# Expert tiles of two 128-slot halves with their own experts, weights brought in twelve parts, and a re-searched instruction order

## The diff under test

Five things are changed together.

- Tiles: a tile is now two halves of 128 slots, and each half has its own start and its own expert. The number of tiles falls from 27 and 19 to 24 and 16. A half is loaded by its own DMA. A gu block is twelve matmuls of 128 columns instead of six of 256.
- Weights: the gate and up matrices come in twelve parts of 512 columns, part n after item n // 2 + 1 has left b1, through a staging area of three parts in `hid`; each is scaled and split on its own. The second attention's buffers no longer wait for them.
- The scheduler: durations, hand-over times (now by pair of engines) and the drain between matmul modes have new values, and a table `EARLY` adds an offset to the priority of each kind of instruction.
- PSUM: tiles of the first part may take only banks 4 to 6.
- The wait for the down-projection matrix is at its first use.

```diff
-TILE = 2 * P
+TILE = P
-N_TILE = [(2 * (e - s) * S + NX * (TILE - 1)) // TILE for s, e in PARTS]
+N_TILE = [-(-((2 * (e - s) * S + NX * (TILE - 1)) // TILE) // 2) for s, e in PARTS]
+N_PART, N_STAGE, PART = 12, 3, 512
+TILES_FROM = 4
...
-HOP = {"pe": 0.25, "act": 0.08, "dve": 0.08, "pool": 0.08, "sp": 2.4}
+HOP = {"pe": (0.15, 0.21, 0.21, 0.235, 0.34), "act": (0.145, 0.034, 0.033, 0.275, 0.2), "dve": (0.147, 0.034, 0.0, 0.086, 0.03),
+       "pool": (0.146, 0.034, 0.105, 0.1, 0.03), "sp": (2.2, 2.0, 2.0, 2.2, 0.1)}
...
+EARLY = {"f1.centre": 1, "f1.ss": -93, "f1.root.n": 762, "f1.xn": -1328, "f1.turn": -7042, "f1.aff": 157, "f1.qk": -93, "f1.hi": 228,
...
         def line(key):
             if key[0] == "moe":
-                return (3 if key[1] < N_PIECES else 2, -way[key], rank[key])
-            return (1 if key[1] else 0, -way[key], rank[key])
+                behind = 3 if key[1] < N_PIECES else 2
+            else:
+                behind = 3 if key[0] == "w" and key[2] != "v2" else 1 if key[1] else 0
+            return (round(1000.0 * behind - way[key] - (EARLY.get(kind(key), 0.0) if self.ops[key][0] else 0.0), 6), rank[key])
...
-        stage = sb("stage", [P, 2 * NX * HID])
-        wgu = stage[:, :].rearrange("p (k n) -> p k n", k=2)
+        stage = sb("stage", [P, 5 * 1024])
+        staged = hid[:, :, :, :].rearrange("p k c s -> p (k c s)").rearrange("p (n m) -> p n m", n=N_STAGE)
...
         def pe_tiles(eng):
...
-                    x_hi, x_lo = xT_t[:, done % 2, 0, :], xT_t[:, done % 2, 1, :]
-                    block = bass.ds(cols[done % 2] + c * P, P)
-                    for w in range(2):
-                        dst = bank[:, w * S:(w + 1) * S]
-                        eng.matmul(dst, wgu_hi[:, w, block], x_hi, start=True, stop=False)
-                        eng.matmul(dst, wgu_hi[:, w, block], x_lo, start=False, stop=False)
-                        ins = eng.matmul(dst, wgu_lo[:, w, block], x_hi, start=False, stop=True)
+                    for t in range(2):
+                        x_hi, x_lo = [xT_t[:, done % 2, k, t * P:(t + 1) * P] for k in range(2)]
+                        block = bass.ds(cols[done % 2][t] + c * P, P)
+                        for w in range(2):
+                            dst = bank[:, w * S + t * P:w * S + (t + 1) * P]
+                            eng.matmul(dst, wgu_hi[:, w, block], x_hi, start=True, stop=False)
+                            eng.matmul(dst, wgu_hi[:, w, block], x_lo, start=False, stop=False)
+                            ins = eng.matmul(dst, wgu_lo[:, w, block], x_hi, start=False, stop=True)
...
-        def act_moe_weights(eng):
-            for k in range(2):
-                yield PLACE["w", 0, "scale%d" % k]
-                eng.wait_ge(s_moew, 32)
-                eng.wait_ge(s_w2, 16 * N_W2)
-                eng.activation(wgu[:, k, :], wgu[:, k, :], ACT.Copy, scale=gains[:, 1:2]).then_inc(su["scaled"], 1)
+        def act_weights(eng):
+            for n in range(N_PART):
+                yield PLACE["w", n, "scale"]
+                eng.wait_ge(s_moew[n % N_STAGE], 16 * (n // N_STAGE + 1))
...
+                eng.activation(staged[:, n % N_STAGE, :], staged[:, n % N_STAGE, :], ACT.Copy, scale=gains[:, 1:2]).then_inc(su["scaled"], 1)
...
+        def pool_weights(eng):
+            for n in range(N_PART):
+                k, cols = part_of_weights(n)
+                yield PLACE["w", n, "hi"]
+                eng.wait_ge(su["scaled"], n + 1)
+                eng.tensor_copy(wgu_hi[:, k, cols], staged[:, n % N_STAGE, :]).then_inc(su["wsplit"], 1)
+                yield PLACE["w", n, "lo"]
+                eng.wait_ge(su["wsplit"], 2 * n + 1)
+                eng.tensor_tensor(wgu_lo[:, k, cols], staged[:, n % N_STAGE, :], wgu_hi[:, k, cols], ALU.subtract).then_inc(su["wsplit"], 1)
...
         def sp_weights(eng):
-            yield 0.0
-            eng.dma_start(wgu[:, 0, :], wg_in).then_inc(s_moew, 16)
-            eng.dma_start(wgu[:, 1, :], wu_in).then_inc(s_moew, 16)
+            for n in range(N_PART):
+                k, cols = part_of_weights(n)
+                yield PLACE["w", n, "load"]
+                eng.wait_ge(x1_done, n // 2 + 2)
+                if n >= N_STAGE:
+                    eng.wait_ge(su["wsplit"], 2 * (n - N_STAGE + 1))
+                eng.dma_start(staged[:, n % N_STAGE, :], (wg_in, wu_in)[k][:, cols]).then_inc(s_moew[n % N_STAGE], 16)
...
-                    eng.dma_start(x_t[:, done % N_X, :, :].bitcast(F32), slot_rows[g][bass.ds(first, TILE), :].rearrange("(t p) c -> p t c", p=P)) \
-                       .then_inc(s_xt[done % N_X], 16)
+                    for t in range(2):
+                        eng.dma_start(x_t[:, done % N_X, t, :].bitcast(F32), slot_rows[g][bass.ds(first[t], TILE), :]).then_inc(s_xt[done % N_X], 16)
```

More of the change, by code:

```diff
@@ L22 @@
 HC = HID // P
-TILE = 2 * P
+TILE = P
 PARTS = ((0, 10), (10, 16))
-N_TILE = [(2 * (e - s) * S + NX * (TILE - 1)) // TILE for s, e in PARTS]
+N_TILE = [-(-((2 * (e - s) * S + NX * (TILE - 1)) // TILE) // 2) for s, e in PARTS]
 N_X, N_G, N_R, N_O = 3, 3, 4, 3
 LOAD = 8
-N_WORD = [-(-n // LOAD) for n in N_TILE]
+N_WORD = [-(-2 * n // LOAD) for n in N_TILE]
 T_MAX = LOAD * max(N_WORD)
+N_PART, N_STAGE, PART = 12, 3, 512
 NBUCKET, MAXDIST = 32, 128
@@ L100, with kind, banks_for @@
 SPARE = 1
+TILES_FROM = 4
 CHAIN = ("f1", "c1", "b1", "f2", "c2", "b2", "h")
-HOP = {"pe": 0.25, "act": 0.08, "dve": 0.08, "pool": 0.08, "sp": 2.4}
-GAP = {"pe": 0.0, "act": -0.09, "dve": -0.08, "pool": 0.05, "sp": 0.1}
+ENGINES = ("pe", "act", "dve", "pool", "sp")
+HOP = {"pe": (0.15, 0.21, 0.21, 0.235, 0.34), "act": (0.145, 0.034, 0.033, 0.275, 0.2), "dve": (0.147, 0.034, 0.0, 0.086, 0.03),
+       "pool": (0.146, 0.034, 0.105, 0.1, 0.03), "sp": (2.2, 2.0, 2.0, 2.2, 0.1)}
+GAP = {"pe": 0.0, "act": -0.11, "dve": -0.083, "pool": 0.05, "sp": 0.1}
 BUSY, WINDOW, WARM = 0.6, 3.42, 0.215
 SHORT = {"var": 0.2, "rank": 0.13}
-LANDS = 2.6
+LANDS = 2.75
+DRAIN = 0.11
+EARLY = {"f1.centre": 1, "f1.ss": -93, "f1.root.n": 762, "f1.xn": -1328, "f1.turn": -7042, "f1.aff": 157, "f1.qk": -93, "f1.hi": 228,
[6 rows of a table added]
+         "b2.var.r": 2287, "b2.v.r": -217, "b2.root.r": 253, "h.tok": -1142, "h.rows": -12, "h.top": 30, "h.twice": -48, "h.gap": -88,
+         "h.both": -455, "h.comb": -128, "h.resid": -16, "h.rank": -906, "h.slot": 323, "h.scatter": 554, "x.load+": 356,
[8 rows of a table added]
+         "h.tok+": 1, "h.rows+": -15, "h.top+": -22, "h.twice+": 787, "h.gap+": -5, "h.both+": -72, "h.comb+": -73, "h.resid+": -6,
+         "h.kept+": -5, "h.rank+": -387, "h.slot+": 24, "h.scatter+": -105, "w.load": -140, "w.scale": 105, "w.hi": 81, "tr.sp": -15,
+         "tr.pe": -10, "tr.to": 2582, "tr.act": 219, "gu.pe": 64, "gu.act": -922, "dn.pe": -401, "dn.act": 505, "tr.sp+": 64,
+         "tr.pe+": 1, "tr.to+": -2, "tr.act+": -46, "gu.act+": 14, "dn.pe+": 2866, "dn.act+": -1, "dn.back+": 144, "fi.resid": 100,
+         "fi.load": 276, "fi.pe": 10, "fi.out": -48, "fi.sp": 9}
+def kind(key):
+    name = key[2].rstrip("0123456789")
+    name = {"k": "q", "row.k": "row.q"}.get(name, name)
+    if key[0] == "moe":
+        of, g, n, _ = PIECES[key[1]]
+        late = g == 0 and 2 * n >= N_TILE[0]
+        return of + "." + name + "+" * late
+    return key[0] + "." + name + "+" * (key[0] != "w" and key[1] > PARTS[0][1])
 def rowwise(key):
     return next((n for n in ("scatter", "back") if key[2][0:-1] == n), None) if key[0] in ("h", "moe") else None
+def banks_for(key):
+    first_part = key[0] == "moe" and key[1] < N_PIECES and PIECES[key[1]][1] == 0
+    return BANKS[TILES_FROM:] if first_part else BANKS
 def each(bank):
@@ L140, in rows @@
         job = "f%d" % a
-        again = self.op((job, i, "again"), "act", 0.7, [(job, i, "hi")])
-        for n, us in (("k", 2.1), ("q", 1.05)):
-            self.op((job, i, n), "pe", 0.5, [last, again] + ([("c%d" % a, i - 2, "end"), ("c%d" % a, i - 2, "clear")] if i > 1 else []),
+        again = self.op((job, i, "again"), "act", 0.72, [(job, i, "hi")])
+        for n, us in (("k", 2.3), ("q", 1.035)):
+            self.op((job, i, n), "pe", 0.445, [last, again] + ([("c%d" % a, i - 2, "end"), ("c%d" % a, i - 2, "clear")] if i > 1 else []),
                     ONE)
@@ L153, in f1 @@
             self.op(("x", i, "load"), "sp", 0.4, [("b1", i - 3, "x1")])
-        last = self.op(("f1", i, "centre"), "pe", 0.54, ([("x", i, "load")] if i > 2 else []) + ([("f1", i - 1, "xn")] if i else []), ONE)
-        last = self.chain("f1", i, last, ("ss", "dve", 0.75), ("root.n1", "pool", 0.95))
+        last = self.op(("f1", i, "centre"), "pe", 0.547, ([("x", i, "load")] if i > 2 else [("w", 0, "x")]) + ([("f1", i - 1, "xn")] if i else []), ONE)
+        last = self.chain("f1", i, last, ("ss", "dve", 0.775), ("root.n1", "pool", 1.025))
         last = self.op(("f1", i, "xn"), "act", 0.62, [last] + ([("f1", i - 1, "turn")] if i else []), (), "mine")
```

(101 more changed lines are left out.)

80 lines of the change are left out of this document (36 added, 44 removed), and 14 rows, old and new, of the table EARLY.

## What the kernel has to compute

```python
h = layernorm(x) * (1 + ca) + sa
x = x + ga * attention1(h, Wq, Wk, Wv, Wo, bias(rel_emb))        # 16 heads of 8
h = layernorm(x) * (1 + cb) + sb
y = h + attention2(rmsnorm(h, g1), wq, wk, wv, wo)                # causal, rotary
xf = rmsnorm(y, g2)                                               # the experts' input
topw, topi = top_k(softmax(xf @ w_router), 2)
combine = one_hot(topi, 8) weighted by topw / sum(topw)
g = silu(einsum('td,xdh->txh', xf, wg))                           # 8 experts, 128 -> 384
u = einsum('td,xdh->txh', xf, wu)
eo = einsum('txh,xhd->txd', g * u, wd)                            # 384 -> 128
x = x + gb * (y + einsum('txd,tx->td', eo, combine))
```

## Where the time went without the edit

| | before |
|---|---|
| median of 3 runs | 887.95 us (887.44 to 889.22) |
| profiled execution, its own time | 892.79 us |
| its span in the trace | 890.9 us |
| TensorE busy (matmul) | 788.3 us, 88% |
| VectorE / ScalarE / GpSimd busy | 616.6 / 543.4 / 316.2 us |
| mean granted TensorE clock | 0.975 of full speed |
| GpSimd on the gate and up matrices (L1567, L1570) | 17.5 us, between 48.1 and 66.2 us |
| chain of waits: PE / DVE / issue / DMA | 37% / 22% / 14% / 10% |

### Profiler output for the unedited kernel

One profiled execution on the slowest core, in us unless ns is written; L12 is line 12 of the kernel. 1 busy time (PEld: TensorE's weight loads), 2 busy tenths in 40 slices (PEclk: granted clock), 3 DMA queues, 4 the chain that ended last, 5 costly groups with the idle time before them and its releaser, 6 DMA issues.

```text
span 890.9 us, 36166 instructions
## 1 busy us (share of the span) xinstructions
PE 788.3 (88%) x15115; PEld 482.6 (54%) x15115; DVE 616.6 (69%) x1534; ACT 543.4 (61%) x961; POOL 316.2 (35%) x449
## 2 busy tenths in 40 slices
PE   6879789989999998988898899998999999759995
PEld 4334445544554554445444556556566666639792
DVE  2564777698588687857867968678665875627773
ACT  3465477866767659576665765856567465315552
POOL 2082113331343234234324212444334563535451
PEclk9999899999999999999999999999999999779998
DMA  6996800000000000000000110011101111125624
GB/s 159 374 334 226 270 3 22 20 21 16 21 26 16 15 18 21 14 19 20 16 21 14 44 33 24 26 30 37 45 27 29 37 41 50 36 63 158 174 79 133
DMA packets 50575, 60.76 MB, mean 68 GB/s; under 512 B 6001, under 2 KB 36977, under 8 KB 50033
## 3 DMA queue, kind: packets, MB, share of 16 engines
q1 hardware_dynamic: 35152, 27.06, 10.6%
q10 hardware_dynamic: 10272, 21.14, 7.2%
q0 software_dynamic: 4992, 10.27, 3.4%
HBM read 22.79 MB, written 35.65 MB: 66 GB/s over the span
## 4 chain that ended last, share of the span: by engine, by line
PE 37%; DVE 22%; issue 14%; DMA 10%; POOL 7%; ACT 7%; SPq 1%; POOLq 0%; DVEq 0%; ACTq 0%
DVE row_max L1347 11%; PE ps L945 8%; DMA slot_rows<-rows,slots 6%; POOL eo_rows L1669 5%; PE ps L772 5%; PE ps L805 5%; PE ps L783 3%; PE ps L828 2%; PE ps L819 2%; PE ps L1031 2%; PE ps L811 1%; ACT stage L1184 1%; ACT probs L1184 1%; DMA eo_rows<-eo_t,to_t 1%; PE ps L903 1%
## 5 line engine op out<-in xcount | busy, mean ns | idle before, releaser
L1347 DVE TENSOR_REDUCE row_max<-ps 128x4 f32<-128x1024 f32 (+1 forms) x256 | 267.1, 1075 | 62.0 <-PE ps L783 42.8
L1184 ACT ACTIVATE probs<-ps 128x1024 f32<-128x1024 f32 x128 | 131.1, 1028 | 45.7 <-PE ps L805 44.0
L1669 POOL DMA_INDIRECT eo_rows<-eo_t,to_t x92 | 89.7, 975 | 100.8 <-ACT eo_t L1235 70.2
L772 PE MATMUL ps<-bias_t,ch 64*32 64x512 f16 x2048 | 106.4, 388 | 19.1 <-DVE row_max L1347 8.8
L1184 ACT ACTIVATE stage<-ps 128x1024 f32<-128x1024 f32 x96 | 97.2, 1030 | 21.3 <-PE ps L811 20.5
L1655 POOL DMA_INDIRECT slot_rows<-rows,slots x64 | 64.8, 1013 | 103.5 <-DMA slot_rows<-rows,slots 64.2
L1023 PE MATMUL ps<-xT_t,wgu_hi 128*128 128x256 f16 x276 | 77.9, 282 | 9.2 <-DVE row_max L1347 4.1
L945 PE MATMUL ps<-probs,v_pad 128*32 128x256 f32 x1024 | 82.3, 391 | 2.3 <-ACT probs L1184 1.8
L1502 DVE SCALAR_TENSOR_TENSOR gate_s<-gate_t,ps 128x256 f32<-128x256 f32 x138 | 57.0, 413 | 37.7 <-ACT gate_t L1229 37.4
L1229 ACT ACTIVATE gate_t<-ps 128x256 f32<-128x256 f32 x138 | 52.6, 386 | 46.9 <-PE ps L1025 41.1
L772 PEld LDWEIGHTS ps<-bias_t,ch 64*32 64x32 f16 x2048 | 29.6, 89 | 89.4 <-issue 39.9
(11 more groups left out here) (165 smaller groups left out, 1534.2 us busy)
## 6 DMA issues: line engine op xcount, KB each, us to landing
slot_rows<-eo_g ACTq DMA_DIRECT2D x1, 12642.0 KB, 51.2
slot_rows<-eo_g ACTq DMA_DIRECT2D x1, 7998.0 KB, 26.7
x_t<-slot_rows SPq DMA_DIRECT2D x46, 129.0 KB, 2.6
eo_g<-eo_rows SPq DMA_DIRECT2D x16, 256.0 KB, 3.4
xT<-in_x SPq DMA_DIRECT2D x16, 128.0 KB, 2.1
kept<-resid SPq DMA_DIRECT2D x16, 128.0 KB, 1.7
resid_b<-kept SPq DMA_DIRECT2D x16, 128.0 KB, 2.6
out_dram<-outT SPq DMA_DIRECT2D x16, 128.0 KB, 2.2
```

Of the source, the lines that this page charges most:

```text
L772: eng.matmul(ps[HR * c:HR * (c + 1), two[r], :].rearrange("p (j s) -> p j s", j=2), csth("flip")[half, :], bias_t[half, way, 2 * g:2 * g + ...
L1184: eng.activation(probs[a][:, 2 * (k % 2):2 * (k % 2) + 2, :], both_of("c%d" % a, i, "e%d" % k), ACT.Exp).then_inc(z["exp"], 1)
L1347: ins = eng.tensor_reduce(row_max[a][:, qt, 4 * g:4 * g + 4].rearrange("p (r j) -> p r j", r=2), of_heads, AX.X, ALU.max)
L1669: eng.indirect_dma_start(out=eo_rows, out_offset=bass.IndirectOffsetOnAxis(ap=to_t[:, done % 4, t:t + 1].bitcast(U32), axis=0), in_=eo_t[: ...
```

## A guess before measuring

The prediction took TensorE to bound the kernel in both stages that hold tiles. Its terms summed as 888 - 9 - 5 - 6 - 4 = 864 us, with a range of 848 to 884 us.

## Timing with the edit

The kernel now needs 6.7% less time.

The kernel after takes 830.13 us (827.8 to 830.4, four runs), the kernel before 888.59 us beside it (887.44 to 890.98). The ratio is 0.933, with a 95% interval of 0.931 to 0.936: 58 us less, where 24 us were forecast, and outside the range of 848 to 884 us.

What follows compares the result with a forecast made beforehand.

Steps and rivals of the forecast that it cites:

- Order and banks: In the attentions, the new order and banks can shift waits either way; counted as 4 us gained.
- Last stretch: Second part, 797 to 867 us: three tiles fewer save 11 us, 48 gate-and-up blocks cost 1.5 us; 9 us gained.
- strongest way to the other side: Gate-and-up blocks: unhidden address arithmetic makes each 1.3 instead of 0.66 us; 915 us in all; chance of slower 0.09.
- First part's tiles: Tiles filling the attentions' gaps, 450 to 755 us: three fewer, 11 us less 2 us for blocks; counted as 5 us.
- Weights off the start: At the start, GpSimd's 17.5 us on the weights leaves the way of the second attention; counted as 6 us.
- The scatter chain before the last stretch: Routing scatters at 755 to 797 us, with 14.5 us of TensorE idle, were said to stay.

## Review

### Why the prediction was wrong

The main cause of the measured outcome is the order of the instructions, which the table of priority offsets sets. With that table emptied and all the rest of the change kept, the kernel took 889.9 us, the time of the kernel before (888.7 us beside it); with it, 830.1 us. On the old design, with tiles of 256 slots and the weights loaded whole at the start, a searched table brought 879.0 us down to 840.6 us. The prediction had the direction right and the size wrong: it said 864 us, 24 us less, from four terms.

- **Order and banks, "4 us gained".** This is the step that failed, by more than fifty us. It held that new priorities and banks shift waits either way in the attentions, beside the premise that TensorE bounds that stage, since it was busy for 286.0 of 305 us in it. But busy was not all work. Of the 891 us before, 41.6 us were warm-up matmuls, which the scheduler puts into gaps and whose results nothing uses, and 90.4 us were idle. The kernel after has 52 us less of these 132 us, and its 13378 attention, norm and routing matmuls, the same number as before, took 551 instead of 566 us. The trace before already had the warm-up matmuls in its list of instruction groups (columns: busy us, mean ns, idle us before them); the table of stretches read for the prediction counts them as busy.
```profile
L1048 PE MATMUL ps<-ones_h 128*128 128x512 f16 x141 | 42.6, 410 | 0.3 <-DVE row_max L1347 0.3
```
  In the kernel after the premise does not hold. With the register work taken out of its gate-and-up matmuls (constant addresses, always the first expert's columns), these took 13.8 us less ahead of the last routing scatter, and that scatter was issued at 720.6 us against 720.2 us (one trace of each). The Trainium skill, "Perfetto Trace Analysis", section "Optimization Strategies", says to optimise the engines that block TensorE's path when it idles for them. Here the gain came without less work for them: on the old design VectorE was busy for 613.0 us with the table empty and 617.9 us with the searched one.
- **Last stretch, "three tiles less, 9 us gained".** This term failed too. It gained nothing: from the issue of the last routing scatter to the end it was 104.2 us before and 105.8 us after, and 106.1 us in the kernel before with only the new tiles put in. Three tiles of 3.7 us went (nearer 4.0 us: the 70 us that the prediction divided by 19 tiles hold 204 down-projection matmuls, 17 tiles), but a gate-and-up block of twelve 128-column matmuls took 1.0 us and not 0.68 us, which gives back 15 us over 48 blocks. The 0.057 us per matmul had been read from transposes whose addresses are constants. With constant addresses in the gate-and-up matmuls too, a block took 0.67 us, these matmuls fell from 114.4 to 84.8 us in all, and the kernel took 818.2 us. The prediction named this mechanism as its strongest way to the other side, and overstated it (1.3 us for a block).
- **First part's tiles, "5 us".** With the new tiles alone put into the kernel before, it took 891.4 us, ratio 1.002 (0.999 to 1.005): nothing, for the same reason, as all gate-and-up blocks together cost 16.6 us more and the down projections 8.2 us less.
- **Weights off the start, "6 us".** The size came near, by luck. With the weights in twelve parts put alone into the kernel before, the ratio was 0.994 (0.991 to 0.997), about 5 us. But the way was not the one described: the first item left its second attention 28 us earlier, the second 1.3 us earlier and the tenth 1 us later, so the lead from the start was gone; where the gain behind the tenth item comes from stays open.
- **The scatter chain before the last stretch, said to stay.** It stays in length (27 and 25 us), but TensorE is busy for 21.6 of 25 us in it now, at a granted clock of 1.00 of full speed, mostly with tiles of the first part (before: 19.9 of 27 us at 0.82).

The parts do not add up to the change in any simple way: without the offsets, the new tiles, the weights in parts, the new scheduler numbers and the bank limit together gave a ratio of 1.001, though the weights alone gave 0.994 and the scheduler numbers with the bank limit 0.988. Each of them also reshuffles the list schedule. With a searched order the new design (830.1 us) leads the old one (840.6 us) by 10 us; whether that is owed to the design or to the better of two searches stays open. Which of the offsets matter stays open as well, and so does the time under a table that no search picked. No kernel took out single entries, and no single wait explains the gain. VectorE's waits for score matmuls ahead of its row maxima in 100 to 450 us fell from 35.2 us (22.6 and 12.6, by line of the matmul) without the offsets to 23.8 us (12.2 and 11.6) with them, and others moved too, one of them from 3.3 up to 13.4 us.

### What to carry to other kernels

Where the order of a kernel comes from a greedy list scheduler, a busy share above 90% is no proof that the order is good. Take filler work such as warm-up matmuls out of the busy time first, add it to the idle time, and read the sum (here 132 of 891 us) as the room that a search over priorities works in; 52 us of it went here. Before halving the columns of a matmul, count the register instructions that its weight load needs, and take its pace from a stream with addresses of the same kind. A change that bundles a search with design changes has to be tried with the search emptied, since the parts by themselves gave at most 1.2% here, and all of them without the offsets nothing.

### What the runs showed of the hardware

Computed addresses set the pace of short matmuls. In the gate-and-up block, every three 128-column matmuls with their weight loads have 46 + 32 = 78 ns of register instructions in the weight queue; three took 0.24 to 0.29 us with them, in most of a block, and 0.17 us in the kernel with constant addresses. With 256 columns three took 0.33 us, and the same 46 and 32 ns of register work did not show.

The mean over all gate-and-up matmuls was 79 ns with computed addresses (114.4 us / 1440) and 59 ns with constant ones (84.8 us / 1440). The Trainium skill, "TensorE: Matmul & The Clock Gate", section "Back-to-back issue gap", gives about 81 ns for a sustained stream of weight load and 128-column matmul. The stream with computed addresses agrees with that; the one with constant addresses is faster, and the measurement decides.
